# Pair products of an embedding table: short loops on TensorE and ScalarE, kept projections, and another order of the first loads

## The edit

TensorE and ScalarE no longer have their instructions written out for each group. The first pair of groups keeps its own code, and the other 19 pairs run in a `Fori` loop on each of the two engines. In the loop ScalarE first copies two groups of x to two fixed stage buffers, and TensorE transposes from these. `xw_sb` grows to all four tiles, so ScalarE no longer waits on VectorE's chunks before it writes. SyncE issues the first 256 KB of x, waits for both copies of w and then issues the 3840 KB; the 1024 KB go out from ScalarE behind the loads of w. ScalarE waits for all of x ahead of its loop. VectorE's instructions differ in the address of the projection alone.

```diff
@@ buffers and counts
+TOGETHER = 2
+    steps = tiles * groups // TOGETHER
+    step_cols = TOGETHER * GROUP * dim
-    early = EARLY_GROUPS * GROUP * dim
+    early = TOGETHER * GROUP * dim
-        xw_sb = sbuf("xw_sb", [P, row])
+        x_stage = [sbuf(f"x_stage{n}", [P, GROUP * dim]) for n in range(2)]
+        xw_sb = sbuf("xw_sb", [P, tiles * row])
@@ SyncE
             sp.dma_start(x_sb[:, 0:early], x_rows[:, 0:early]).then_inc(x_first_early_landed, DMA_DONE)
-            sp.dma_start(x_sb[:, early:row], x_rows[:, early:row]).then_inc(x_first_late_landed, DMA_DONE)
+            for landed in w_landed:
+                sp.wait_ge(landed, DMA_DONE)
             sp.dma_start(x_sb[:, row:tiles * row], x_rows[:, row:tiles * row]).then_inc(x_rest_landed, DMA_DONE)
@@ TensorE
-            for t in range(tiles):
-                tile_of_groups(t)
+            pe.wait_ge(x_first_early_landed, DMA_DONE)
+            for n in range(TOGETHER):
+                turn(n, x_sb[:, n * GROUP * dim:(n + 1) * GROUP * dim])
+            for landed in w_landed:
+                pe.wait_ge(landed, DMA_DONE)
+            for n in range(TOGETHER):
+                pe.wait_ge(turned_copied, n + 1)
+                project(n)
+            with pe.Fori(1, steps) as s:
+                for n in range(TOGETHER):
+                    pe.wait_ge(staged, s * TOGETHER + (n - TOGETHER + 1))
+                    turn(n, x_stage[n][:, :])
+                for n in range(TOGETHER):
+                    pe.wait_ge(turned_copied, s * TOGETHER + (n + 1))
+                    project(n)
@@ ScalarE
+            def stage(s, n):
+                nc.scalar.copy(x_stage[n][:, :],
+                               x_sb[:, bass.ds(s * step_cols + n * GROUP * dim, GROUP * dim)]).then_inc(staged, 1)
             def copy_projected(...)
-                act.wait_ge(chunk_ready, t * len(chunks) + (group_last_chunk[g] + 1))
                 nc.scalar.copy(
-                    xw_sb[:, g * GROUP * dim:(g + 1) * GROUP * dim].rearrange(
+                    xw_sb[:, bass.ds(s * step_cols + n * GROUP * dim, GROUP * dim)].rearrange(
...
             for h, landed in enumerate(w_landed):
                 act.dma_start(w_twice[h * dim:(h + 1) * dim, :], w).then_inc(landed, DMA_DONE)
-            for t in range(tiles):
-                copy_tile(t)
+            act.dma_start(x_sb[:, early:row], x_rows[:, early:row]).then_inc(x_first_late_landed, DMA_DONE)
+            for n in range(TOGETHER):
+                copy_turned(0, n)
+            for n in range(TOGETHER):
+                copy_projected(0, n)
+            act.wait_ge(x_first_late_landed, DMA_DONE)
+            act.wait_ge(x_rest_landed, DMA_DONE)
+            with act.Fori(1, steps) as s:
+                for n in range(TOGETHER):
+                    stage(s, n)
+                for n in range(TOGETHER):
+                    copy_turned(s, n)
+                for n in range(TOGETHER):
+                    copy_projected(s, n)
@@ VectorE
-                            xw_sb[:, i * dim:(i + 1) * dim].unsqueeze(1).to_broadcast([P, later, dim]),
+                            xw_sb[:, t * row + i * dim:t * row + (i + 1) * dim].unsqueeze(1).to_broadcast([P, later, dim]),
@@ build
-    nc = bacc.Bacc("TRN2", target_bir_lowering=False, num_devices=1)
+    nc = bacc.Bacc("TRN2", target_bir_lowering=False, num_devices=1, dynamic_dma_scratch_size=1024)
```

More of the change, by code:

```diff
@@ L12 @@
 GROUP = 4
-EARLY_GROUPS = 2
+TOGETHER = 2
 DMA_DONE = 16
@@ L33, in rec_pair_products @@
     chunk_pairs = [pair_start(end) - pair_start(first) for first, end in chunks]
-    group_last_chunk = [max(c for c, (first, _) in enumerate(chunks) if first <= min(g * GROUP + GROUP, fields - 1) - 1)
-                        for g in range(groups)]
     uses = len(chunks) // SLOTS
+    steps = tiles * groups // TOGETHER
+    step_cols = TOGETHER * GROUP * dim
     assert len(chunks) == uses * SLOTS
@@ L71, in rec_pair_products @@
         x_rest_landed = sem("x_rest_landed")
+        staged = sem("staged")
         turned = sem("turned")
@@ L89, in store_tile @@
                     slot = c % SLOTS
-                    sp.wait_ge(chunk_ready, t * len(chunks) + (len(chunks) + c + 1))
+                    sp.wait_ge(chunk_ready, t * len(chunks) + (c + 1))
                     sp.nop(nofuse=True)
@@ L108, in _, with turn, project @@
         def _(pe):
-            def turn(t, g):
+            def turn(n, x_group):
                 for k in range(GROUP // PAIR):
-                    at = (g * GROUP + k * PAIR) * dim
-                    last = nc.tensor.transpose(xT_ps[g % 2][:, k, :], x_sb[:, t * row + at:t * row + at + P], ident[:, :])
+                    last = nc.tensor.transpose(xT_ps[n][:, k, :], x_group[:, k * P:(k + 1) * P], ident[:, :])
                 last.then_inc(turned, 1)
-            def project(t, g):
-                pe.wait_ge(turned_copied, t * groups + (g + 1))
+            def project(n):
                 for f in range(GROUP):
@@ L121, in project @@
                     d_rows = slice(side * dim, (side + 1) * dim)
-                    last = nc.tensor.matmul(xw_ps[g % 2][:, side, pair * dim:(pair + 1) * dim],
-                                            xT_sb[d_rows, g % 2, pair, :], w_twice[d_rows, :], start=True, stop=True)
+                    last = nc.tensor.matmul(xw_ps[n][:, side, pair * dim:(pair + 1) * dim],
+                                            xT_sb[d_rows, n, pair, :], w_twice[d_rows, :], start=True, stop=True)
                 last.then_inc(projected, 1)
[L126 to L141, removed]
@@ L147, in _ @@
+            with pe.Fori(1, steps) as s:
[5 more added lines that the diff above has]
+                    project(n)
         @block.scalar
         def _(act):
-            def copy_turned(t, g):
-                act.wait_ge(turned, t * groups + (g + 1))
-                nc.scalar.copy(xT_sb[:, g % 2, :, :], xT_ps[g % 2][:, :, :]).then_inc(turned_copied, 1)
@@ L153, in copy_projected, with copy_turned @@
-            def copy_projected(t, g):
-                act.wait_ge(projected, t * groups + (g + 1))
-                act.wait_ge(chunk_ready, t * len(chunks) + (group_last_chunk[g] + 1))
+            def stage(s, n):
+                nc.scalar.copy(x_stage[n][:, :],
+                               x_sb[:, bass.ds(s * step_cols + n * GROUP * dim, GROUP * dim)]).then_inc(staged, 1)
+            def copy_turned(s, n):
+                act.wait_ge(turned, s * TOGETHER + (n + 1))
+                nc.scalar.copy(xT_sb[:, n, :, :], xT_ps[n][:, :, :]).then_inc(turned_copied, 1)
@@ L157, in copy_projected @@
+            def copy_projected(s, n):
+                act.wait_ge(projected, s * TOGETHER + (n + 1))
                 nc.scalar.copy(
-                    xw_sb[:, g * GROUP * dim:(g + 1) * GROUP * dim].rearrange(
+                    xw_sb[:, bass.ds(s * step_cols + n * GROUP * dim, GROUP * dim)].rearrange(
                         "p (pair side e) -> p side pair e", side=PAIR, e=dim),
-                    xw_ps[g % 2][:, :, 0:GROUP // PAIR * dim].rearrange(
+                    xw_ps[n][:, :, 0:GROUP // PAIR * dim].rearrange(
@@ L161, in copy_projected @@
                         "p side (pair e) -> p side pair e", e=dim)).then_inc(xw_ready, 1)
[L163 to L172, removed]
@@ L182, in _ @@
                 dve.sem_inc(slot_free[slot], DMA_DONE)
-            dve.sem_inc(chunk_ready, len(chunks))
             def multiply_tile(t):
```

## The computation

```python
PAIR_I, PAIR_J = np.triu_indices(40, k=1)
xw = jnp.einsum('bfd,de->bfe', inputs, w)
p = xw[:, PAIR_I, :] * inputs[:, PAIR_J, :]
return p.reshape(B, -1)
```

## Baseline

| | before |
|---|---|
| time, median of 3 runs | 260.82 us (260.55 to 260.86) |
| time of the profiled execution | 260.72 us |
| span of the profiled execution | 258.6 us |
| VectorE busy | 219.3 us (85%), 156 instructions |
| TensorE matmul busy | 65.6 us (25%), 400 instructions |
| ScalarE busy | 27.9 us (11%), 81 instructions |
| DMA | 107.58 MB, mean 416 GB/s; the main queue 96.8% of 16 engines |

### One profiled run, no edit

One profiled execution on the slowest core, in us unless ns is written; L12 is line 12 of the kernel. 1 busy time (PEld: TensorE's weight loads), 2 busy tenths in 40 slices (PEclk: granted clock), 3 DMA queues, 4 the chain that ended last, 5 costly groups with the idle time before them and its releaser, 6 DMA issues.

```text
span 258.6 us, 1204 instructions
## 1 busy us (share of the span) xinstructions
PE 65.6 (25%) x400; PEld 49.6 (19%) x400; DVE 219.3 (85%) x156; ACT 27.9 (11%) x81; POOL 0.7 (0%) x6
## 2 busy tenths in 40 slices
PE   1599440254610051054800050154100000000000
PEld 1477330133510031033600030033100000000000
DVE  0299999999969999999859999999759999999200
ACT  3244010011300011011300011011200000000000
POOL 1000000000000000000000000000000000000000
DMA  7968899999999999999999999999999999999995
GB/s 283 457 274 380 356 413 404 428 420 485 399 418 427 452 426 419 480 422 409 424 432 436 439 418 461 425 425 429 416 431 439 433 459 417 435 433 450 394 447 246
DMA packets 5205, 107.58 MB, mean 416 GB/s; under 512 B 720, under 2 KB 720, under 8 KB 848
## 3 DMA queue, kind: packets, MB, share of 16 engines
q1 hardware_dynamic: 5040, 107.48, 96.8%
q10 hardware_dynamic: 160, 0.03, 0.1%
HBM read 5.28 MB, written 102.24 MB: 416 GB/s over the span
## 4 chain that ended last, share of the span: by engine, by line
DVE 67%; DMA 22%; issue 2%; PE 0%; DVEq 0%; ACTq 0%; ACT 0%; SPq 0%
DVE products L194 67%; DMA out_dram<-products 19%; DMA w_twice<-w_dram 3%; PE xw_ps L122 0%; DVEq L46 0%; ACTq L175 0%; ACT xw_sb L157 0%; SPq L91 0%; DVEq L191 0%
## 5 line engine op out<-in xcount | busy, mean ns | idle before, releaser
L194 DVE TENSOR_TENSOR products<-xw_sb,x_sb 128x2496 f32<-128x2496 f32 (+12 forms) x156 | 219.3, 1493 | 21.7 <-ACT xw_sb L157 11.3
L122 PE MATMUL xw_ps<-w_twice,xT_sb 64*128 64x64 f32 x320 | 43.4, 429 | 114.5 <-ACT xT_sb L151 109.2
L122 PEld LDWEIGHTS xw_ps<-w_twice,xT_sb 64*128 64x128 f32 x320 | 37.0, 321 | 126.7 <-ACT xT_sb L151 115.0
L157 ACT COPY xw_sb<-xw_ps 128x256 f32<-128x256 f32 x40 | 15.1, 377 | 150.6 <-DVE products L194 135.4
L113 PE MATMUL xT_ps<-ident,x_sb 128*128 128x128 f32 x80 | 25.4, 441 | 3.6 <-DMA x_sb<-x_dram 3.6
L151 ACT COPY xT_sb<-xT_ps 128x256 f32<-128x256 f32 x40 | 14.9, 381 | 3.7 <-PE xT_ps L113 3.5
L113 PEld LDWEIGHTS xT_ps<-ident,x_sb 128*128 128x128 f32 x80 | 12.6, 208 | 7.2 <-issue 3.6
L151 ACT ACT_TABLE_LOAD x1 | 1.3, 1283 | 1.9 <-issue 1.9
L104 POOL TENSOR_SCALAR_AFFINE_SELECT ident<-ident 128x128 f32<-128x128 f32 x1 | 0.3, 292 | 0.2 <-POOL ident L102 0.2
L102 POOL MEMSET ident<- 128x128 f32 x1 | 0.2, 204 | 0.3 <-POOLq L217 0.3
L217 POOL MEMSET const-bfloat16-1.0<- 128x1 bf16 x1 | 0.1, 101 | 0.0
## 6 DMA issues: line engine op xcount, KB each, us to landing
out_dram<-products SPq DMA_DIRECT2D x8, 3360.0 KB, 14.7
out_dram<-products SPq DMA_DIRECT2D x4, 4320.0 KB, 15.8
out_dram<-products SPq DMA_DIRECT2D x4, 4128.0 KB, 16.6
out_dram<-products SPq DMA_DIRECT2D x4, 4032.0 KB, 15.0
out_dram<-products SPq DMA_DIRECT2D x4, 2400.0 KB, 16.0
out_dram<-products SPq DMA_DIRECT2D x4, 2112.0 KB, 16.9
out_dram<-products SPq DMA_DIRECT2D x4, 1248.0 KB, 16.1
x_sb<-x_dram SPq DMA_DIRECT2D x1, 3840.0 KB, 13.7
```

The costliest lines, as they stand in the source:

```text
L122: last = nc.tensor.matmul(xw_ps[g % 2][:, side, pair * dim:(pair + 1) * dim], xT_sb[d_rows, g % 2, pair, :], w_twice[d_rows, :], start=Tru ...
L157: nc.scalar.copy(xw_sb[:, g * GROUP * dim:(g + 1) * GROUP * dim].rearrange("p (pair side e) -> p side pair e", side=PAIR, e=dim), xw_ps[g ...
L194: last = nc.vector.tensor_tensor(products[slot][:, at:at + later * dim].rearrange("p (j e) -> p j e", e=dim), xw_sb[:, i * dim:(i + 1) * d ...
```

## Timing with the edit

Run time went down by 0.52%.

| | before | after |
|---|---|---|
| time, median | 260.77 us (260.55 to 261.04) | 259.37 us (259.04 to 259.99) |
| ratio | | 0.9948, 95% interval 0.9935 to 0.9961 |
| span of the profiled execution | 258.6 us | 257.1 us |
| VectorE busy, its start | 219.3 us, 11.30 us | 219.3 us, 8.45 us |
| ScalarE busy | 27.9 us | 44.0 us |

What follows compares the result with a forecast made beforehand. The prediction took the kernel to be bound by its transfers: 4.7 us gap less 0.7 staying and 0.8 for the later long load gave 3.2 us less, so 257.5 us, between 255.7 and 259.6.

Steps and rivals of the forecast that it cites:

- The gap: DMA stretch from 13 to 39 us, at 354 instead of 432 GB/s: 4.7 us lost, about 0.7 us expected to stay.
- w came as forecast: Start of the kernel: w expected at about 4.2 us, with only 256 KB of x going out ahead of it.
- the 7 us foreseen: VectorE's start, expected at about 7 us instead of 11.30, with the rest of the first tile landing near then.
- not 5.0: Load of the rest of the first tile: 5.0 us before; expected issued near 1.9 us and landed near 7 us.
- The cost of the later long load: Long load at the start, issued about 2.7 us later: expected to cost about 0.8 us of idle DMA.
- the loops and TensorE's other work lie off the path: TensorE and ScalarE: five pairs in 35 us against a tile of about 58 us; VectorE's waits on later projections are nothing.
- the gap's remainder: Part of the 13 to 39 us loss expected to stay after the change: about 0.7 us.
- The slower time that it named: VectorE runs out of its first eight fields at about 27 us, stores starve, about 264 us; slower had chance 0.09.
- the 11.6 that the forecast allowed: ScalarE's loop: steps over 11.6 us, or the long load landing near 24 us, would make VectorE run out.

## Review

### Why the way was right and the size was not

The main cause of the gain: w arrives early, so VectorE starts at 8.45 us instead of 11.30 and the stores never starve. With the order of the loads alone, and no loop, the kernel took 258.44 us against 260.76, 2.32 us less; with the loops alone, and the old order, it took 261.48 us, 0.72 us more. Both together measured 259.37 us.

**What bounds the kernel was read rightly.** The forecast said that transfers set the time at 432 GB/s, and that they starve from 13 to 39 us because VectorE starts late behind the second copy of w. The gap was put at 4.7 us, of which 0.7 would stay. The DMA share of that stretch went from 0.83 to 1.00: all of it went. w came as forecast (4.2 us; the long load behind it was issued at 4.43 us). VectorE started 1.4 us later than the 7 us foreseen, since the 1024 KB took 6.41 us and not 5.0. That left no gap, because the long load still had the engines busy until 17.1 us.

**The cost of the later long load was mis-sized: 0.8 us forecast, 2.1 us measured.** This load of 3840 KB ended at 17.1 us on the median DMA engine, and at 15.0 us before. The 0.8 us at its start were right (first packet at 6.5 instead of 5.7 us). Missing was a load that runs more slowly. About 0.5 us went to its first packets, which took 1177 to 1314 ns on average instead of 1138; from 6.5 to 13 us the engines were busy and moved 400 GB/s. With the 1024 KB on the same queue as the long load, instead of ScalarE's, the same packets took 1138 to 1159 ns (the kernel before with the second copy of w issued by SyncE, ahead of the long loads); why two queues should slow them no run shows. About 0.8 us went at its end. The earlier VectorE put its first store into the queue at 11.28 us, 6 us ahead of the load's end, and the load's last packets then slowed: from 13 to 18 us the engines were busy for 0.92 of the time and moved only 325 GB/s. Two runs on the kernel before, with that early w and no loops, show it. With the first store held until the load had landed the packets kept 1138 ns, but the engines then idled 1.8 us and the time was 259.23 us. With the store held until two thirds of that load had landed, and the load split there, the rate in those 5 us was 421 GB/s and the time 257.15 us, against 296 GB/s and 258.54 us with the store queued at once. The split was not tried alone. What slows the packets inside the DMA engines no row shows.

**The step that failed outright: the loops and TensorE's other work lie off the path.** The forecast put their cost at nothing, since VectorE does not wait for them. By waits that is so; VectorE never waited for a projection after its start. But the loops cost 0.87 us: written out, with all else of the change kept, the kernel took 258.50 us. The cost goes with the number of instructions that run. The loops add 249 in the record (1445 against 1196). 120 transposes that nothing reads cost 0.70 us written out, 480 one-element copies on ScalarE 1.28 us, and 320 instructions of TensorE fewer, with matmuls of twice the width, gave back 0.89 us. Over twelve kernels it is 2.5 ns for each instruction. The page of the profile has no line for it. The packets show where it goes: one of the sixteen DMA engines falls behind the others while TensorE and ScalarE run, and a store has ended only when all engines have. In the changed kernel the last engine was 1.0 us behind the median at 54 us, 2.5 us at 93 us, shortly before the loops ended, and 2.8 us at the end; with 120 transposes more, in a loop that ended at 140.3 us, it was 3.7 us behind at 130 us and 4.1 us at the end. The rate is not the same everywhere: with the order of the loads alone TensorE works until 181 us, and the lag stayed between 1.2 and 1.5 us from 72 us on. What holds that engine up stays open. The instruction loads that the trace records on their own queue fell from 3 packets to none with the loops, and the lag grew all the same, so it is not these. The record that is kept of each instruction is a rival that no run excludes: if it is the cause, an execution of which none is kept would not pay.

**The sum.** Gap 4.4 us, as the packets have it, less 2.1 us for the long load, is 2.3 us; 2.32 were measured for the order alone. Less 0.9 for the loops that leaves 1.4 us, as measured; agreement to a tenth is partly luck, since medians of the same kernel differ by that much. The forecast had 4.7 - 0.7 - 0.8 = 3.2 us: the gap's remainder too pessimistic, the load's cost 1.3 us too small, the loops missing. The slower time that it named, a starved VectorE behind slow loop steps, did not happen: a step took 4.04 us of the 11.6 that the forecast allowed.

### What to carry to other kernels

When a kernel is bound by transfers, an idle gap that is closed early is worth its length only if the passage into the next stretch keeps its rate: read share and GB/s together, since busy engines at a low rate are a loss that the share hides. Try the first store shortly before the load ahead of it ends: here 2.4 us ahead beat both 7 us ahead and after the landing, by 1.4 and 2.1 us. Count instructions even on engines with nothing to do: at 2.5 ns each, fewer and larger ones (here one matmul for two fields) shortened a transfer-bound kernel that never waits for them, and short loops lengthened it by their bookkeeping. Whether an execution of which no instruction record is kept pays this too is not shown.

### What the runs showed of the hardware that was not expected

- Where instructions of TensorE or ScalarE were added that nothing needs, in a loop or not, each cost 2.4 to 2.9 ns of the whole, through one DMA engine that ends last. The recorded instruction loads do not explain it: the queue for them went from 3 packets to none with the loops, and the time still rose. The Trainium skill, "Runtime: NRT & Kernel Launch", section "Instruction fetch mechanics", warns that a taken branch can force a fetch when its target lies outside the window that is held. No run here shows such a stall (a step of the loop took 4.04 us each time), and straight code cost as much per instruction.
- Load packets of 30,720 bytes took 1138 ns in the kernel before. They took 1808 ns on average in the last quarter of the load when a store had been queued behind them nearly 7 us ahead of its end (the kernel before with the second copy of w issued by SyncE, ahead of the long loads).
- One load of 32 KB whose source has a leading dimension of 2 has the packets of two DMA engines (130 in place of 160) and took 14.84 us, among the packets of x; two loads of 16 KB, ahead of all but 256 KB of x, took 3.0 us each in the changed kernel.
